# Wide attention: where GpSimd scales the probabilities among its other stages

## The edit

On GpSimd the stage `scale_probs` moves from the fourth place of the list to the second, directly behind `root`; `layer_norm_root` follows it, and then `split_ctx`, so that these two also change places. No instruction is added, removed or resized, and no semaphore changes.

```diff
                 pool.memset(squares[:], EPS).then_inc(made, 1)
-                pipeline(pool, UNITS, PER, [(7, root), (5, split_ctx), (4, layer_norm_root), (9, scale_probs), (0, fetch)], 2)
+                pipeline(pool, UNITS, PER, [(7, root), (9, scale_probs), (4, layer_norm_root), (5, split_ctx), (0, fetch)], 2)
```

## The computation

```python
q = (hidden_states @ Wq).reshape(B, Sq, H, D)
k = (encoder_hidden_states @ Wk).reshape(B, Skv, H, D)
v = (encoder_hidden_states @ Wv).reshape(B, Skv, H, D)
q = rmsnorm(q, gq)
k = rmsnorm(k, gk)
scores = jnp.einsum('bqhd,bkhd->bhqk', q, k) * scale
attn = jax.nn.softmax(scores, axis=-1)
out = jnp.einsum('bhqk,bkhd->bqhd', attn, v).reshape(B, Sq, H * D)
return out @ Wo
# its input: x = x + experts(x), then _layernorm(x)
```

## Where the time went without the edit

| | before |
|---|---|
| median of three runs | 953.59 us |
| the profiled execution, its own time | 951.57 us |
| its span | 949.9 us |
| granted TensorE clock, mean | 0.929 |
| TensorE matmul busy | 794.0 us (84%) |
| VectorE busy | 656.5 us (69%) |
| GpSimd busy | 544.9 us (57%) |
| ScalarE busy | 487.3 us (51%) |
| GpSimd, inverse roots (L1878) | 128 of 1016 ns |
| GpSimd, scaling of the probabilities (L1871) | 64 of 613 ns |

### One profiled run, no edit

How to read it: one execution, slowest core, us unless ns; L and a number is a source line. 1 busy time by engine, 2 the same in 40 slices (tenths; PEclk the granted TensorE clock), 3 DMA queues, 4 the chain that set the end, 5 groups by cost and what they waited for, 6 DMA issues and landing times. The chain is left out here.

```text
span 949.9 us, 21138 instructions
## 1 busy us (share of the span) xinstructions
PE 794.0 (84%) x5992; PEld 665.5 (70%) x5992; DVE 656.5 (69%) x1561; ACT 487.3 (51%) x1088; POOL 544.9 (57%) x838
## 2 busy tenths in 40 slices
PE   1688988865736999559999999999999999848997
PEld 1556776655635888437888888888888888647886
DVE  5488888834443878348777877877887877526784
ACT  2467677620214555225556555556555555415664
POOL 6479888822672888345555555555555554205663
PEclk9989999965567999879999999999999999988999
DMA  3724433349224333210111111110101111001221
GB/s 105 192 85 169 146 132 141 136 194 338 86 102 165 106 105 106 68 53 12 38 43 43 41 42 36 41 41 29 32 28 41 41 42 40 8 17 56 77 67 56
DMA packets 67041, 78.41 MB, mean 83 GB/s; under 512 B 15130, under 2 KB 59422, under 8 KB 66210
## 3 DMA queue, kind: packets, MB, share of 16 engines
q1 hardware_dynamic: 59282, 51.44, 17.3%
q10 hardware_dynamic: 4624, 17.83, 4.7%
q0 software_dynamic: 3072, 8.39, 2.8%
HBM read 42.11 MB, written 35.52 MB: 82 GB/s over the span
## 5 line engine op out<-in xcount | busy, mean ns | idle before, releaser
L1878 POOL TENSOR_TENSOR w_rnorm<-w_ssq,minus_half 128x4 f32<-128x4 f32 x128 | 128.6, 1016 | 11.8 <-DVE w_ssq L1782 9.8
L1871 POOL TENSOR_TENSOR w_pn<-w_probs,w_rsums 128x256 f32<-128x256 f32 x64 | 39.2, 613 | 131.1 <-DVE w_rsums L1790 131.1
L1701 PE MATMUL w_o_ps<-w_weights,e_weights 128*128 128x256 f32 x768 | 108.2, 291 | 1.4 <-DVE e_weights L1806 1.4
L1652 PE MATMUL w_q_ps<-w_weights,w_xnt 128*128 128x512 f32 x384 | 102.0, 401 | 0.4 <-DVE w_qn L1798 0.3
L1701 PEld LDWEIGHTS w_o_ps<-w_weights,e_weights 128*128 128x128 f32 x768 | 96.8, 192 | 1.6 <-DVE e_weights L1806 1.6
L1782 DVE TENSOR_REDUCE w_ssq<-w_squares 128x4 f32<-128x516 f32 x128 | 86.2, 687 | 12.8 <-ACT w_squares L1729 10.3
L1652 PEld LDWEIGHTS w_q_ps<-w_weights,w_xnt 128*128 128x128 f32 x384 | 72.9, 191 | 20.1 <-DVE w_qn L1798 1.9
L1750 ACT CAST e_weights<-w_y_ps 128x512 fp32r<-128x512 f32 x64 | 37.7, 589 | 89.7 <-PE w_y_ps L1690 89.6
L1798 DVE TENSOR_TENSOR w_kn<-w_k_ps,w_rnorm 128x512 f32<-128x512 f32 x64 | 44.2, 691 | 52.1 <-POOL w_rnorm L1878 51.8
L679 POOL TENSOR_TENSOR n_kb<-n_kt,n_mask 128x512 f32<-128x512 f32 x64 | 64.8, 1041 | 4.3 <-ACT n_kt L516 4.3
L1645 PE MATMUL w_k_ps<-w_weights,w_cts 128*128 128x512 f32 x192 | 62.6, 435 | 3.8 <-DVE w_kn L1798 3.7
(11 more groups left out here) (246 smaller groups left out, 2103.8 us busy)
## 6 DMA issues: line engine op xcount, KB each, us to landing
rows_scratch<-n_zeros ACTq DMA_DIRECT2D x17, 1024.0 KB, 4.4
e_xb<-rows_scratch SPq DMA_DIRECT2D x39, 128.0 KB, 2.0
rows_scratch<-e_yb SPq DMA_DIRECT2D x39, 128.0 KB, 1.7
n_xt<-in_x_dram SPq DMA_DIRECT2D x16, 128.0 KB, 2.6
n_xres<-in_x_dram SPq DMA_DIRECT2D x16, 128.0 KB, 2.0
x_scratch<-n_xres SPq DMA_DIRECT2D x16, 128.0 KB, 1.7
ternary<-x_scratch SPq DMA_DIRECT2D x4, 512.0 KB, 6.5
w_weights_raw<-in_w_wo_dram SPq DMA_DIRECT2D x1, 2048.0 KB, 13.6
```

The lines of the kernel that those rows point to most:

```text
L1652: mm = pe.matmul(q_ps[:], xnt[:, a, k, :], wq[:, b, k, cols], start=(a + b + k == 0), stop=(b == 1 and k == DK - 1))
L1701: mm = pe.matmul(o_ps[:, 0:DIM], y[:, a, h, :], w.product(b, q * QUAD + h), start=(q + h + a + b == 0), stop=(q == NQ - 1 and h == QUAD - ...
L1878: pool.tensor_tensor(rnorm[:, i, :], ssq[:, i, :], minus_half[:].to_broadcast([P, QUAD]), ALU.pow).then_inc(rnorm_made, 1)
```

## On the chip

Change in run time: +2.1%.

With the change the kernel takes 973.62 us (median of six runs, 971.54 to 976.40), against 953.35 us before (median of six, 950.59 to 955.33). The ratio is 1.0214, its 95% interval 1.0188 to 1.0241. The kernel is slower, clear of the noise; whether by more than 2% the interval leaves open.

The account below looks back on a forecast made before the run. TensorE was taken to carry the time, held by a GpSimd-VectorE loop growing 1.8 us per tile; less 0.4 slack, 1.4 us over 15 to 16 tiles adds 21 to 953.6. Forecast 974 us, 8 in 10 between 961 and 982.

Parts of the forecast that it names:

- The change brings the scaling almost nothing: On GpSimd's scaling (w_pn): it already starts 0.17 us behind the root, released by w_rsums, so moving it gains almost nothing.
- Both pieces land in front of the roots, 1.8 us per tile: On GpSimd, layer-norm root (about 1.0 us) and context split (0.8 us) delay the next inverse roots, 1.8 us per tile.
- 1.8 less a slack of 0.4 leaves 1.4 us per tile: At TensorE's key projection: loop growth of 1.8 us, less 0.4 us of slack, costs 1.4 us per tile.
- its tightest place is the third step behind the layer norm: TensorE's least slack: keys' normalisation (w_kn) ends at 620.24, next key projection starts at 620.65, 0.4 us.
- Nothing accumulates from tile to tile: In a tile's fourth step, no such work is added, so the loop meets TensorE again and no delay carries over.
- 15 to 16 tiles give 21 us: Over the whole wide attention: 1.4 us per tile in 15 to 16 tiles adds 21 us to 953.6.
- The other side: TensorE's weight-load waits for w_pn (2.7 us over 42 steps) vanish, slack absorbs the roots' delay: 950 us; no separate chance given.

## Looking back

### Why the prediction was right, and which step of it missed

**Main cause.** The change slows the kernel by 2.1% (953.35 to 973.62 us) because it puts two pieces of GpSimd's work, 1.8 us per tile, between the scaling of the probabilities and the next inverse roots. There they lengthen a loop: roots on GpSimd, the normalisations up to the sums of the probabilities on VectorE, scaling on GpSimd, next roots. TensorE, which carries the stage, then waits for the normalised keys to leave the bank, 7.1 us in 40 steps of the steady part, where it had no such wait before, and its weight loads wait 6.4 us for the normalised queries in the same steps. A tile takes 27.22 us instead of 25.73. It was shown by runs: with the three stages in the change's order but the gather of the experts' rows moved ahead of them, so that the stretch between scaling and roots in the split's step shrinks from 2.3 to 0.7 us, the kernel took 955.86 us and the ratio was 1.0008 (0.9989 to 1.0026); the same move of the gather without the change gave 0.9996. The gather's own lateness is not the cause: in the changed kernel no instruction waited for the gathered rows in the steady part.

**"The change brings the scaling almost nothing": right.** Before the change GpSimd had been idle for 0.17 us when the scaling's input came in the layer-norm step, so an earlier place could not start it earlier. After it, GpSimd waits 4.2 us at most instead of 3.4 for the same input, and TensorE's weight loads wait 4.4 us for the scaled probabilities instead of 2.7.

**"Both pieces land in front of the roots, 1.8 us per tile": right.** Each alone has its share: with the layer-norm root alone behind the scaling the kernel took 963.27 us (ratio 1.0085, period up 0.58 us), with the split alone 965.04 us (1.0103, up 0.74 us). That lateness as such does no harm was shown by giving the layer-norm root to the next step, in the idle time behind the inverse roots: it starts 3.1 us behind the scaling's start instead of 0.9 us, and the ratio was 0.9990 (0.9965 to 1.0015). The Trainium skill ("PSUM — Partial Sum Buffer", Engine vs sequencer instructions) calls the queue of GpSimd strictly first-in, first-out. The trace agrees: GpSimd idled 4.10 us in front of the scaling, the layer norm's statistics were there for the last 1.3 us of them, and it didn't touch the root that stood behind.

**"1.8 less a slack of 0.4 leaves 1.4 us per tile": the size right, the place not.** Measured were 1.49 us. The steps are counted by the key projections of a tile: the first follows the roots behind the layer-norm root, the second the roots behind the split, and the fourth is the last before the next layer norm. The step of the prediction that failed is "its tightest place is the third step behind the layer norm", with the end of the normalised keys as the measure. TensorE pays in the second step. From one key projection to the next it takes 7.68 us there instead of 6.64 (616.23 to 623.91 in the changed kernel, 607.78 to 614.42 before), 1.04 us of loss; and the query projection behind it loses 0.3 us more, since the normalised queries are late as well, which shows in the third interval (6.56 us instead of 6.23). With 0.09 us in the first step and none in the fourth that makes 1.45 us for this tile. In the third step the key projection starts 0.3 us after the keys have left the bank, without a wait. What I had not looked at is the normalised queries, which come behind the keys in the same loop. Counted from the key projection ahead of the layer-norm step (601.49 before, 609.85 in the changed kernel), they are done 1.75 us later in the second step (614.74 and 624.85), so the 1.8 us of growth were sized well. The query projection behind them starts 1.42 us later (615.22 and 625.00), so the slack used up there was 0.33 us. That it lies near the 0.4 us read at the keys of the third step is luck. In the third step before the change the queries had less slack than the keys, too: they were done at 621.23 and the query projection started at 621.45, 0.2 us.

The slack towards one consumer is not the whole of it in another way, too. With the split behind the scaling in the fourth step, where the key projection's slack is largest, the kernel took 961.23 us (ratio 1.0072): in the layer-norm step VectorE has 1.6 us of tile work in the loop, and TensorE's matmuls then waited for the scaled probabilities, 7.0 us in 41 steps instead of 2.0 in 42.

**"Nothing accumulates from tile to tile": right.** In the fourth step the interval of the key projections is as before (6.26 against 6.27 us), and the period is constant over the stage but for its alternation of 0.4 us between odd and even tiles (0.2 before).

**"15 to 16 tiles give 21 us": near the measured growth, in part by luck.** The time grew by 20.3 us in the medians. In the profiled executions the stage grew by 24.3 us from the first layer-norm root to the sixteenth and the rest shrank by 4.4 us. Those fifteen periods at 1.49 us are 22.4 us, and the first two took 1.9 us more than that. The part ahead of the stage isn't touched by the change, and its length differs between all the traces of this study (the first layer-norm root starts between 404.9 and 411.4 us), so that part is no effect of the order. The forecast of 21 us had neither of these parts, and that it came so close to 20.3 rests on them as well as on the price of a tile.

**The other side** (waits of TensorE for the scaling go away, 950 us) had no share: those of its weight loads grew from 2.7 to 4.4 us.

### What to carry to other kernels

On an engine that issues in order, as GpSimd did here, work that is not urgent belongs in the idle time in front of a wait, not behind the instruction that ends it: what stands behind is in the loop with the next step. Price a reordering by the length of that loop and by the slack of each consumer that can meet it, step by step, and not by the busy share of the engine; GpSimd was 57% busy here, and 1.8 us of its work in the wrong gap cost 1.5 us of each tile. To test such a reading, shorten the same stretch by moving something else out of it.

### What the runs showed of the hardware

TensorE's busy share hides most of such a loss. Over the six 50 us stretches from 470 to 770 us the mean matmul busy time fell from 49.14 to 47.48 us, 3.4%, and that of the weight loads from 41.40 to 38.63 us, 6.7%, while the tiles per time fell by 5.5% (25.73 / 27.22). Small waits show as longer matmuls: the mean of the query projections' matmuls rose from 395 to 403 ns; where the weight loads waited 0.44 us for the queries, the six matmuls took 1.66 us instead of 1.56, with no wait of their own. The Trainium skill ("Perfetto Trace Analysis", Identifying the Most-Contended Engine) says that matmul busy share is no good measure of how near a kernel is to its limit, and names the busy share of the weight loads as one of two to use in its place. In this case that share did follow the tiles more closely.

At the start of the stage the clock differs from run to run. From 420 to 440 us the kernel before had TensorE at full clock, and the changed kernel had these two stretches (columns as in the earlier trace rows):

```profile
420.00:430.00 10.00, 9.11 (x68) 6.83 (x67) 7.53 (x17) 5.14 (x10) 4.72 (x10) 0.88 0.01 2
430.00:440.00 10.00, 8.49 (x62) 6.86 (x62) 6.38 (x14) 4.78 (x9) 6.51 (x7) 0.83 0.09 28
```

The first two tiles took 45.3 us instead of 40.5, 1.9 us more than twice 1.49. In the second stretch the clock fell from the upper level of 2.4 GHz to the lower of 1.2 for some of the time, behind a wait of 1.40 us for the keys; three matmuls of the key projection then took 1.58 us, where they take 0.96 at the upper level. But the run with the layer-norm root one step later, which has no loss in its period, also took 44.1 us for these tiles, with a granted clock of 0.83 from 420 to 430 us. So I count the start's share as not settled: it may be the change's, and it may be chance.
